# Edge stage of a five-layer graph network: VectorE's copies, casts and scalar products as two-operand instructions

### What does this kernel compute?

```python
def hgt_conv(x, src, dst, ntype, etype, Wk, Wq, Wv, Wa, pri, att, msg, skip):
    k, q, v = (typed_linear(x, ntype, W).reshape(n, H, HD) for W in (Wk, Wq, Wv))   # H, HD = 4, 32
    kw = typed_linear_heads(k[src], etype, att)
    a = jnp.sum(kw * q[dst], axis=-1) * pri[:, etype].T / np.float32(np.sqrt(HD))
    amax = jax.ops.segment_max(a, dst, num_segments=n)
    ae = jnp.exp(a - amax[dst])
    w = ae / jax.ops.segment_sum(ae, dst, num_segments=n)[dst]
    m = typed_linear_heads(v[src], etype, msg) * w[:, :, None]
    h = typed_linear(jax.ops.segment_sum(m, dst, num_segments=n).reshape(n, D), ntype, Wa)
    alpha = jax.nn.sigmoid(skip)[ntype][:, None]
    return h * alpha + x * (1.0 - alpha)
h = x
for l in range(5):
    h = hgt_conv(h, src, dst, ntype, etype, Wk[l], ...)
return layernorm(x + h)
```

### What does the change do?

The one-hot matrix of a position, four instructions that each compare a bf16 row of indices with one scalar per partition, becomes one instruction that compares an f32 row of indices with a broadcast tensor of the four scalars. Copies between SBUF tensors become the maximum of a tensor with itself, and the products with a scalar per partition become products with a broadcast tensor. Copies out of PSUM (L1383, L1411) stay. The bf16 row of indices is dropped.

```diff
@@ edges_ of VectorE
                 def onehot(q, b):
-                    for j in range(4):
-                        last = dve.tensor_scalar(oh[:, b, j, :], iota_nb[:], dloc[:, at(4 * q + j)], None,
-                                                 ALU.is_equal)
-                    return last
+                    return dve.tensor_tensor(
+                        oh[:, b], iota_n[:].rearrange("p (s c) -> p s c", s=1).broadcast_to((P, 4, P)),
+                        dloc[:, at(4 * q, 4)].rearrange("p (s c) -> p s c", c=1).broadcast_to((P, 4, P)),
+                        ALU.is_equal)
...
-                        dve.tensor_copy(seg_now[:], seg_cap[:, at(n), :].rearrange("p a c -> p (a c)"))
-                        dve.tensor_copy(join_now[:], join_bwd[:, at(n * BS, BS)])
+                        caps, joined = seg_cap[:, at(n), :].rearrange("p a c -> p (a c)"), join_bwd[:, at(n * BS, BS)]
+                        dve.tensor_tensor(seg_now[:], caps, caps, ALU.max)
+                        dve.tensor_tensor(join_now[:], joined, joined, ALU.max)
...
-                            dve.tensor_scalar(ends[:, e, :], same_step[:], mT[:, lane:lane + 1], None, ALU.mult)
+                            dve.tensor_tensor(ends[:, e, :], same_step[:], mT[:, lane:lane + 1].broadcast_to((P, BS)),
+                                              ALU.mult)
...
-                        dve.tensor_copy(last_max[:, 0:1], run_f[:, BS:BS + 1])
+                        dve.tensor_tensor(last_max[:, 0:1], run_f[:, BS:BS + 1], run_f[:, BS:BS + 1], ALU.max)
...
-                        dve.tensor_copy(wmsg[:, b, :, D:AW], w).then_inc(s_wm, 1)
+                        dve.tensor_tensor(wmsg[:, b, :, D:AW], w, w, ALU.max).then_inc(s_wm, 1)
...
-                        dve.tensor_copy(idx_now[:, 1 - slot // BQ, :], idx[:, at((n + 1) * BS, BS)]).then_inc(s_idx, 1)
+                        ahead = idx[:, at((n + 1) * BS, BS)]
+                        dve.tensor_tensor(idx_now[:, 1 - slot // BQ, :], ahead, ahead, ALU.max).then_inc(s_idx, 1)
```

More of the change, by code:

```diff
@@ L86, in gnn @@
         iota_n = sb("iota_n", [P, P])
-        iota_nb = sb("iota_nb", [P, P], BF16)
         iota_p = sb("iota_p", [P, 1])
@@ L539, in _ @@
             pool.iota(iota_n[:], [[1, P]], base=0, channel_multiplier=0,
-                      allow_small_or_imprecise_dtypes=True)
-            pool.iota(iota_nb[:], [[1, P]], base=0, channel_multiplier=0,
                       allow_small_or_imprecise_dtypes=True)
```

### What does the profiler show before the change?

How to read it: one execution, slowest core, us unless ns; L and a number is a source line. 1 busy time by engine, 2 the same in 40 slices (tenths; PEclk the granted TensorE clock), 3 DMA queues, 4 the chain that set the end, 5 groups by cost and what they waited for, 6 DMA issues and landing times.

```text
span 6470.6 us, 170540 instructions
## 1 busy us (share of the span) xinstructions
PE 4658.5 (72%) x33358; PEld 3972.0 (61%) x33359; DVE 4967.9 (77%) x14638; ACT 4069.0 (63%) x10772; POOL 4216.8 (65%) x4619
## 2 busy tenths in 40 slices
PE   7766666697666666976666679766666797666676
PEld 6656555576655665766665567665555676655663
DVE  6677777776777777777777777777777778777777
ACT  3466666645666666456666654666666547666665
POOL 1577777526777775277777743777777347777774
PEclk9888888898888888988888889888888898788877
DMA  6433333353333333533333335333333353333332
GB/s 219 145 108 106 107 107 107 89 237 108 107 107 107 107 106 99 235 100 107 107 107 107 108 119 216 101 107 107 107 107 107 140 195 102 106 106 107 106 107 61
DMA packets 305707, 782.53 MB, mean 121 GB/s; under 512 B 105615, under 2 KB 138740, under 8 KB 304532
## 3 DMA queue, kind: packets, MB, share of 16 engines
q0 software_dynamic: 196080, 535.69, 28.4%
q1 hardware_dynamic: 109092, 241.62, 9.9%
HBM read 572.56 MB, written 195.88 MB: 119 GB/s over the span
## 4 chain that ended last, share of the span: by engine, by line
PE 29%; DVEq 22%; issue 18%; DVE 17%; POOL 7%; DMA 4%; ACT 2%; ACTq 1%; POOLq 0%; SPq 0%
DVEq L1475 7%; POOL rows L567 7%; DVEq L1465 6%; PE ps L705 5%; PE ps L867 4%; PE ps L900 4%; DMA rows<-table,idx_now 3%; PE ps L905 3%; PE ps L729 3%; DVEq L287 3%; PE ps L716 3%; PE ps L699 2%; DVE prod L1459 2%; DVE oh L1352 2%; DVE wmsg L1436 1%
## 5 line engine op out<-in xcount | busy, mean ns | idle before, releaser
L567 POOL DMA_INDIRECT rows<-table,idx_now x4085 | 3958.6, 969 | 1383.4 <-issue 1140.2
L1017 ACT ACTIVATE prod<-iota_n,dloc 128x128 bf16<-128x128 f32 x6240 | 1983.4, 389 | 21.0 <-issue 1.8
L899 PE MATMUL ps<-zeros,identb 128*128 128x132 bf16 x2080 | 517.6, 249 | 1441.2 <-DVE wmsg L1436 1207.9
L867 PE MATMUL ps<-qn,ohT 128*128 x8320 | 1446.1, 328 | 81.3 <-issue 62.8
L867 PEld LDWEIGHTS ps<-qn,ohT 128*128 128x128 f32 x8320 | 1266.7, 232 | 161.5 <-issue 143.4
L899 PEld LDWEIGHTS ps<-zeros,identb 128*128 128x128 bf16 x2080 | 226.6, 109 | 1615.1 <-issue 1478.9
L1022 ACT ACTIVATE ohf<-prod,ones 128x512 f32<-128x512 bf16 x1040 | 750.6, 722 | 717.2 <-PE ps L905 630.1
L900 PE MATMUL ps<-wmsg,ohf 128*128 128x132 f32 x4160 | 1122.4, 358 | 0.0
L905 PE MATMUL ps<-wmsg,ohf 128*128 128x132 f32 x4160 | 979.2, 324 | 0.0
L1432 DVE TENSOR_TENSOR wmsg<-rows,weight 128x512 f32<-128x512 f32 x980 | 680.1, 694 | 332.9 <-issue 308.0
L1459 DVE TENSOR_TENSOR prod<-ps,rows 128x512 f32<-128x512 f32 x1040 | 715.1, 688 | 259.1 <-DMA rows<-table,idx_now 126.2
(11 more groups left out here) (169 smaller groups left out, 5582.5 us busy)
## 6 DMA issues: line engine op xcount, KB each, us to landing
table<-rows SPq DMA_DIRECT2D x245, 768.0 KB, 3.3
stage<-table SPq DMA_DIRECT2D x8320, 1.0 KB
rows<-table,idx_now POOLq DMA_INDIRECT x4085
rows<-in_node_type SPq DMA_DIRECT2D x5, 2613.0 KB, 10.6
rows<-stage SPq DMA_DIRECT2D x65, 128.0 KB
rows<-in_node_type SPq DMA_DIRECT2D x5, 512.0 KB, 4.4
out<-h SPq DMA_DIRECT2D x3, 704.0 KB
idx_row<-row_of SPq DMA_DIRECT2D x65, 0.5 KB
```

Source lines behind the costliest of these rows:

```text
L567: pool.indirect_dma_start(out=rows[:, slot, j, :], out_offset=None, in_=table, in_offset=bass.IndirectOffsetOnAxis(ap=idx_now[:, half, c:c ...
L867: last = pe.matmul(ps[:, 2 + b, j * P:(j + 1) * P], ohT[:, b, j, :], qn[:, at(ts[j]), :].rearrange("p a c -> p (a c)"), start=True, stop=True)
L899: pe.matmul(bank[:, AW:2 * AW], identb[:], zeros[:], start=True, stop=True)
L1017: act.activation(squares[:, turn % 2, j * P:(j + 1) * P], iota_n[:], ACT.Square, bias=dloc[:, at(4 * q + j)], scale=-1.0)
```

### How long did it take before?

| | |
|---|---|
| median of 3 runs | 6473.64 us |
| profiled execution: its span | 6470.6 us |
| TensorE busy | 4658.5 us (72%) |
| VectorE busy | 4967.9 us (77%) |
| ScalarE busy | 4069.0 us (63%) |
| GpSimd busy | 4216.8 us (65%) |
| chain that ended last, by engine | PE 29%, VectorE's sequencer (DVEq) 22%, issue 18%, VectorE 17%, GpSimd 7%, DMA 4% |

### Did it help?

The edit cost 1.5% of the run time.

The changed kernel takes 6568.45 us (median of 4 runs, 6563.36 to 6571.35) against 6471.81 us before in the same session: the ratio is 1.0149, 95% interval 1.0135 to 1.0162, so it is 97 us slower. Its profiled execution has a span of 6569.6 us.

The account below looks back on a forecast made before the run. The prediction took GpSimd's gathers to pace the edge stage. Held gathers would save 94 us, less some 10 us where other engines set the pace: 6474 - 84 = 6390 us, range 6360 to 6445 us.

Parts of the forecast that it names:

- The gathers set the pace: Edge stage, 300 to 1252 us: GpSimd's gathers follow one another, one in 1.27 us, and GpSimd hardly waits for VectorE.
- VectorE gets some 47 us shorter, which adds nothing to the sum: One-hot: four comparisons of 0.78 us become one two-operand instruction of some 0.69 us; no gain while gathers set the pace.
- Some gathers are held, 23 ns each on average, 94 us in all: Edge stage's 4085 gathers: mean 969 ns, 23 ns over the median, because some are held; 94 us in all.
- VectorE's copies and scalar forms hold them; two-operand forms do not, for the weighting runs beside gathers that keep their length: Edge stage: copies and scalar forms keep GpSimd from SBUF until they end; the two-operand weighting (L1432) does not.
- So 94 us leave the path: Edge stage's gathers: without the held ones, 4085 x 23 ns = 94 us are saved.
- The 10 us taken off the 94: Some 10 us less gain for places where VectorE or TensorE sets the pace, such as the turn of the loop.
- The strongest way to the other side: One-hot's second SBUF operand holds gathers: 520 comparisons, half of 0.69 us each, 180 us against 94; about 6560 us; slower 0.05.

### Why was the prediction wrong?

The main cause of the loss is the one-hot as a single two-operand instruction of 0.69 us. A gather takes 0.945 us as a rule. One that starts while VectorE runs an instruction with both operands in SBUF is held, which means lengthened, until that instruction ends, and in this edge stage the gathers set the pace. The gathers that start in the new one-hot lost 71.2 us in this way. Done alone, this one part of the change gives the whole loss (6568.67 us; the full change 6568.45 us, before 6471 to 6472 us). The same comparison as four two-operand instructions of 128 elements gives 6501.3 us.

The step that failed is the one that named the holder: the forecast had copies and scalar forms hold the gathers and two-operand forms leave them alone. Step by step:

- "The gathers set the pace": right in the main. The gathers' busy time rose by 103 us and the time by 97 us.
- "VectorE gets some 47 us shorter, which adds nothing to the sum": right. Its one-hot took 51 us less and the kernel was slower. Where the four comparisons were replaced by one of 8 elements and all else was alike, VectorE spent 324 us less on them, but the time fell by only 28 us, while VectorE's wait for gathers rose from 157 to 304 us.
- "Some gathers are held, 23 ns each on average, 94 us in all": right as a size. Counted gather by gather it is 95.5 us.
- "VectorE's copies and scalar forms hold them; two-operand forms do not, for the weighting runs beside gathers that keep their length": this step failed, and for the gathers it was the wrong way round. Of the 95.5 us before, 79.3 us fall on gathers that start inside the weighting of the values (`wmsg<-rows,weight`, 0.69 us), which has two SBUF operands, and 3.2 us on those that start inside the four scalar comparisons. The forecast took one long gather, at 616.92 us, that ended together with the comparisons. That gather starts 0.15 us into a weighting, which explains its length, and it was the fourth comparison that waited: it took 0.355 us where the three ahead of it took 0.249 us each, and it ended 0.02 us after the gather. That gathers ran beside the weighting at full speed was true of those that started before it, of most in its first 0.05 us, and of those near its end.
- "So 94 us leave the path": of these only the 3.2 us of the scalar comparisons left it. The weighting's share rose to 113.1 us and the new one-hot added 71.2 us. With the one-hot cut to 8 elements, so without SBUF copies, scalar comparisons and the long one-hot in a position, the mean gather stayed at 971 ns, against 969 ns before and 994 ns after. The 10 us taken off the 94 for places where another engine sets the pace hang on a gain that did not come, so no run shows them.
- "The strongest way to the other side: the second SBUF operand itself holds the gathers, about 6560 us": the right mechanism, at a time 8 us from the measured one, but that closeness is luck, as two of its parts were wrong and cancelled. It let every second-position one-hot hold a gather for half its length, 180 us, less the 94 us of held gathers that would go. In fact 284 gathers were held there, 0.25 us each, the 94 us did not go, and the weighting's holds grew by 34 us.

The Trainium skill, "SBUF — State Buffer", section "Who interferes with whom", says that a VectorE instruction with two SBUF inputs contends with a GpSimd instruction that reads SBUF, as its second input comes through the read interface that the two share. This case's trace agrees: 284 of 295 gathers that start in the two-operand one-hot are held, and none of 438 that start in the product of keys and queries, as long but with one operand in PSUM. A gather takes its row numbers from an SBUF column (the kernel's `idx_now`), and that it is this read which waits is my reading, not shown by a run of its own: the hold hits a gather's start and nothing later.

What stays open: the weighting was not touched, yet its holds rose from 79 to 113 us with the long one-hot (111 us with the one-hot alone) and to 87 to 93 us in the kernels with the one-hot put back, split in four or cut to 8 elements. With the whole change more gathers start inside it (426 for 370) and more of those are held (368 for 269). That the new delays shift how the engines meet is argued, not shown. For the same reason the 21 us that the two-operand copies and small products cost without the one-hot are measured (6492.97 us), but traced only as far as the weighting's 93 us in place of 79, and they do not add to the one-hot's loss: with the long one-hot the kernel takes the same time with them and without. TensorE's mean granted clock does not explain the loss: it was 0.843 before, 0.840 after and 0.836 in the profile of the kernel with the one-hot cut, which is the fastest.

### What carries over to other kernels?

Beside GpSimd gathers that set the pace, the length of each unbroken VectorE instruction with two SBUF operands is a cost on the gathers: here a one-hot of 0.69 us cost each gather that it held 0.25 us, and pieces of 0.28 us cost 0.07 us. A scalar form, or several short pieces, can be faster even where VectorE itself then takes longer. An operand in PSUM held none here. To find who holds whom, sort the long instructions by what was running when they started, over all of them, and not by what ended with them in one example.

### What did the runs show of the hardware?

- Copies between SBUF tensors did not hold gathers (none of the 102 that started in the copy behind the weighting was held); they waited for them, and only late in a gather. Of these 980 copies 235 started 0.20 to 0.35 us before a gather's end: these took 296 ns in the median and 199 ns at least. The 464 that started elsewhere inside a gather took 168 ns in the median and 203 ns at most. The scalar comparisons waited too: 159 started 0.30 to 0.35 us before a gather's end and took 354 ns in the median, where all 2080 have a median of 247 ns. As a two-operand maximum the copy no longer waited there: 170 started 0.20 to 0.35 us before a gather's end and took 171 ns at most. The copy's durations (ns minimum/median/maximum, kernel before, then after):

```profile
L1436 DVE COPY wmsg<-weight x980: 160/168/300, 292.4 to 6341.0; 128x16 f32<-128x16 f32 x196
```

```profile
L1435 DVE TENSOR_TENSOR wmsg<-weight x980: 159/169/236, 290.3 to 6439.5; 128x16 f32<-128x16 f32 x196
```

- A two-operand instruction that starts inside a gather hardly waits for it: such weightings took 0.725 us at most in either kernel, for 0.69 us in the median. So in these kernels a two-operand instruction and a gather met at the gather's start, and a copy and a gather in the gather's late part.

- The Trainium skill, "SBUF — State Buffer", section "Who interferes with whom", says that copies and scalar forms in their two-port modes contend with GpSimd too, and that whoever starts first keeps the ports for the whole instruction. The copies' waits agree with the first half. With a gather taken as one instruction the second half does not hold here, since a copy that starts early in a gather of 0.945 us keeps its 168 ns. Gathers that started inside the scalar comparisons lost only 3.2 us in all before the change.
